# Two heads stages and two context stages of a transformer kernel paired with other side work

**Profile.** One profiled execution on the slowest core, in us unless ns is written; L12 is line 12 of the kernel. 1 busy time (PEld: TensorE's weight loads), 2 busy tenths in 40 slices (PEclk: granted clock), 3 DMA queues, 4 the chain that ended last, 5 costly groups with the idle time before them and its releaser, 6 DMA issues.

```text
span 1353.5 us, 19411 instructions
## 1 busy us (share of the span) xinstructions
PE 1085.8 (80%) x6344; PEld 656.0 (48%) x6344; DVE 843.3 (62%) x2302; ACT 552.7 (41%) x1128; POOL 385.4 (28%) x430
## 2 busy tenths in 40 slices
PE   4688879988769966888999989899873988199994
PEld 2245545655344642333544434365541577077873
DVE  4777548576687587776776767197572646033386
ACT  2332136332356621555566546754321523033441
POOL 3331024210455220042000200043246105744552
PEclk9998979986789975899999999999975999589997
DMA  7247629460002803032333200070013004343655
GB/s 187 70 105 133 95 84 321 78 95 0 1 1 70 153 0 48 1 48 82 60 48 48 35 14 2 1 199 1 1 40 112 1 17 119 115 126 98 211 178 191
DMA packets 63201, 107.90 MB, mean 80 GB/s; under 512 B 13433, under 2 KB 35291, under 8 KB 62816
## 3 DMA queue, kind: packets, MB, share of 16 engines
q1 hardware_dynamic: 55104, 76.61, 25.5%
q0 software_dynamic: 7680, 17.07, 3.5%
q10 hardware_dynamic: 320, 12.98, 3.0%
HBM read 74.75 MB, written 48.89 MB: 91 GB/s over the span
## 4 chain that ended last, share of the span: by engine, by line
PE 50%; DVE 25%; issue 9%; ACT 7%; another core or an unknown queue 5%; DMA 2%; POOL 1%; SPq 1%; ACTq 0%; DVEq 0%; POOLq 0%
PE psum L1047 6%; PE psum L926 4%; PE psum L712 4%; DVE mx L1793 4%; PE psum L896 4%; PE psum L948 3%; PE psum L824 3%; PE psum L1066 3%; PE psum L799 2%; DVE H L1380 2%; PE psum L810 2%; DVE small L1557 2%; PE psum L611 2%; DVE work L1570 2%
## 5 line engine op out<-in xcount | busy, mean ns | idle before, releaser
L1793 DVE TENSOR_REDUCE mx<-psum 128x1 f32<-128x512 f32 (+3 forms) x384 | 195.8, 551 | 79.6 <-PE psum L896 40.2
L799 PE MATMUL psum<-area 128*128 128x308 f32 x256 | 102.9, 489 | 26.5 <-issue 11.1
L896 PE MATMUL psum<-stack_area 96*128 96x512 bf16 (+3 forms) x288 | 98.8, 354 | 31.4 <-DVE mx L1793 26.7
L2084 POOL TENSOR_TENSOR work<-work,small 128x308 f32<-128x308 f32 x108 | 75.9, 708 | 148.3 <-DVE small L1573 148.2
L1289 ACT ACTIVATE work<-psum 128x512 f32<-128x512 f32 (+1 forms) x192 | 92.3, 527 | 58.1 <-PE psum L951 37.9
L1047 PE MATMUL psum<-area,work 128*128 x384 | 97.2, 399 | 13.6 <-issue 10.7
L948 PE MATMUL psum<-stack_area 98*128 98x512 bf16 (+3 forms) x288 | 94.0, 339 | 12.3 <-ACT work L1289 5.8
L1939 DVE TENSOR_TENSOR work<-work,psum 128x256 f32<-128x256 f32 x56 | 23.5, 419 | 126.9 <-ACT work L1326 78.4
L1289 ACT ACTIVATE HT<-psum 128x384 f32<-128x384 f32 (+2 forms) x192 | 80.8, 466 | 52.1 <-PE psum L951 34.1
L810 PE MATMUL psum<-const_tile,work 128*77 128x128 f32 x512 | 82.2, 287 | 24.2 <-ACT stack_area L1210 10.4
L2003 POOL TENSOR_SCALAR rstd<-mv 128x4 f32<-128x4 f32 (+1 forms) x26 | 6.1, 236 | 334.8 <-DVE mv L1390 280.0
(11 more groups left out here) (266 smaller groups left out, 2448.3 us busy)
## 6 DMA issues: line engine op xcount, KB each, us to landing
rows_by_slot<-in_unused_rows ACTq DMA_DIRECT2D x2, 6336.0 KB, 32.4
W<-rows_by_slot SPq DMA_DIRECT2D x48, 264.0 KB
stack_area<-parts_a0q SPq DMA_DIRECT2D x24, 128.0 KB, 4.2
stack_area<-parts_a0k SPq DMA_DIRECT2D x24, 128.0 KB, 6.5
stack_area<-parts_a1q SPq DMA_DIRECT2D x24, 128.0 KB, 4.5
stack_area<-parts_a1k SPq DMA_DIRECT2D x24, 128.0 KB, 7.0
H<-outs_by_token SPq DMA_DIRECT2D x6, 512.0 KB
area<-outs_by_token SPq DMA_DIRECT2D x6, 512.0 KB
```

The source lines that it names most:

```text
L799: done = pe.matmul(s, queries[:, g // 2 if masked else g, t * P:(t + 1) * P], keys[:, g, :, :].rearrange("p j k -> p (j k)"), start=True, ...
L896: done = pe.matmul(u.bank(k)[:, 0:cols], stack["q"][0:KSTACK, j, t * P:(t + 1) * P], stack["k"][0:KSTACK, j, half * SPAN:half * SPAN + col ...
L1793: dve.tensor_reduce(mxt[n % 2][:, j, t, half:half + 1], u.bank(k)[:, 0:cols], AX.X, ALU.max).then_inc(*u.empties(k))
L2084: pool.tensor_tensor(ex3, ex3, small[:, of_i + 4:of_i + 8].unsqueeze(2).to_broadcast([P, HPG, CTX]), ALU.mult).then_inc(ctx_prob, 1)
```

**Old kernel.**

- time, median of 3 runs: 1360.02 us (1357.59 to 1361.7)
- the profiled execution: 1354.77 us, span 1353.5 us
- mean granted TensorE clock: 0.901 of full speed
- TensorE matmul busy (PE): 1085.8 us, 80% of the span
- VectorE busy (DVE): 843.3 us, 62%
- ScalarE busy (ACT): 552.7 us, 41%
- GpSimd busy (POOL): 385.4 us, 28%
- chain that ended last: PE 50%, DVE 25%, issue 9%, ACT 7%

**Task.**

```python
# linear attention, 16 heads of 16, causal
q, k = elu(x @ Wq.T + bq) + 1, elu(x @ Wk.T + bk) + 1
kv_cum = cumsum(einsum('bhtd,bhte->bhtde', k, v), axis=2)
out = einsum('bhtd,bhtde->bhte', q, kv_cum) / max(q . cumsum(k), 1e-6)
x = x + out @ Wo.T + bo
# cross-attention with exp features
z = einsum('nshd,ed->nshe', heads_of(layernorm(x)), fm_w) + fm_b
query = concatenate([exp(z), exp(-z)])              # the same for keys and values of ctx_1024
x = x + softmax(query @ keys.T / 16) @ values @ fc_w.T + fc_b
# spline feed-forward: choose one of 64 tiles per token, small spline, layer norm
x = x + spline_ffn(layernorm(x))
# then softmax attention, masked cross-attention, mixture of experts
```

**Change tried.** The order of the stages becomes: heads of batch 0 beside the inputs of batch 1 (with an extra side step at every fourth main step); heads of batch 1 beside attention output and features of batch 0; context of batch 0 beside attention output and features of batch 1; context of batch 1 beside context output, spline chain and attention inputs of batch 0, with two side steps per main step. `linear_heads` runs its 32 items as one sequence, without a stop between groups, with the sums 3 items behind the scores and the turn one item behind the last sum. To let stages run beside each other, PSUM banks are dealt out anew (scores of the heads get four banks; features of batch 1 use the side banks), the temporary of the values moves from `work[0]` to `work[6 + b]`, the stack slots of batch 1 are swapped, and some waits are added or dropped.

```diff
-HEADS_LAG = 2
+FEATURES_LEAD = 2
+HEADS_LAG = 3
...
-        STACK_SLOTS = (0, 1, 0, 1, 1, 0, 1, 0, 1, 0, 2, 1, 0, 2, 1, 0)
+        STACK_SLOTS = (0, 1, 0, 1, 0, 1, 0, 1, 1, 0, 2, 1, 0, 2, 1, 0)
...
-        def plan_heads(b):
-            u_scores["a", b] = turns(MAIN_S, 32)
+        def plan_heads(b, others):
+            u_scores["a", b] = turns(MAIN_S + others, 32)
...
+        def plan_features(b, banks):
+            u_out["a", b], u_ln["b", b], u_features[b] = turns(banks, 8), turns(banks, 4), turns(banks, GROUPS * SPANS + 2)
...
-        plan_heads(0)
-        plan_after_heads(0)
-        plan_heads(1)
-        plan_after_heads(1)
+        plan_heads(0, MAIN_T)
+        plan_heads(1, SIDE)
+        plan_features(0, MAIN_T)
+        plan_context(0, "b")
+        plan_features(1, SIDE)
+        plan_context(1, "b")
...
+        HEAD_ITEMS = GROUPS * TILES
+        HEADS_STEPS = HEAD_ITEMS + HEADS_LAG + 3
+
+        def last_of_half(item):
+
+            if 0 <= item < HEAD_ITEMS and item % TPS == TPS - 1:
+                return item // TILES, item % TILES // TPS
...
# in_order, the same for every engine
-            advance(e["linear_heads"](0), other)
-            advance(chain(pause(1), e["attention_out"](0, "a"), e["feature_inputs"](0), e["context"](0, "b")), other)
+            advance(e["linear_heads"](0), other, extra_every=4)
             drain(other)
+            for b, main in ((0, e["linear_heads"](1)), (1, e["context"](0, "b"))):
+                other = chain(e["attention_out"](b, "a"), e["feature_inputs"](b))
+                advance(main, other, FEATURES_LEAD)
+                drain(other)
             e["between"]("linear")
             other = chain(e["context_out"](0, "b"), e["spline"](0), e["attention_inputs"](0))
-            advance(chain(e["linear_heads"](1), pause(1), e["attention_out"](1, "a"), e["feature_inputs"](1), e["context"](1, "b")), other)
+            advance(e["context"](1, "b"), other, extra_every=1)
             e["between"]("contexts")
             drain(other)
             e["between"]("softmax")
...
# TensorE
+                for n in range(HEADS_STEPS):
+                    if n < HEAD_ITEMS:
+                        g, t = n // TILES, n % TILES
...
+                        if t == 0:
+                            pe.wait_ge(stack_landed[slot].sem, 16 * STACK_DMAS * loads_by["a", b, g])
+                        pe.wait_ge(*score.vacant(n))
...
+                    m = n - HEADS_LAG
+                    if 0 <= m < HEAD_ITEMS:
...
+                        pe.wait_ge(*score.empty(m))
+                        a = work[m % 4]
...
+                    if last := last_of_half(m - 1):
+                        g, c = last
+                        pe.wait_ge(*heads[c].empty(2 * g))
+                        head_turn(b, heads[c], 2 * g + 1, work[4 + c])
+                    yield
...
# ScalarE, context
+                        elif q == 0 and (phase, b) == ("b", 0):
+                            act.wait_ge(*u_scores["a", 1].full(HEAD_ITEMS - 1))
...
# VectorE, linear_heads
-                if b:
-                    dve.wait_ge(*u_ctx_turn["b", 0].full(31))
...
+                    if last := last_of_half(n - HEADS_LAG - 2):
+                        g, c = last
+                        head_norm(b, g, c, heads[c], 2 * g + 1, DEN_EPS)
...
# VectorE, context
-                if not masked:
-                    dve.wait_ge(value_done, b + 1)
-                elif b == 0:
+                if b:
+                    dve.wait_ge(*u_ctx_turn[phase, 0].full(count - 1))
+                elif masked:
                     dve.wait_ge(weighted_done, 12 * len(GROUP_ORDER))
                 else:
-                    dve.wait_ge(*u_ctx_turn["e", 0].full(count - 1))
+                    dve.wait_ge(linear_summed, BATCH * HEAD_ITEMS)
+                    for heads in u_heads["a", 1]:
+                        dve.wait_ge(*heads.full(2 * GROUPS - 1))
...
# SyncE
-                if (phase, b) == ("a", 1) and slot == 0:
-                    sp.wait_ge(ctx_summed, 8)
...
                     if g + 1 < GROUPS:
                         load_stacks("a", b, g + 1)
-                    yield from pause(TILES + HEADS_LAG)
+                    elif b == 0:
+                        load_stacks("a", 1, 0)
+                    yield from pause(TILES)
+                yield from pause(HEADS_STEPS - HEAD_ITEMS)
...
                 if where == "linear":
-                    load_stacks("a", 1, 0)
```

More of the change, by code:

```diff
@@ L458, in plan_context @@
             u_ctx_sum[phase, b] = turns((4, 5), 8 if phase == "b" else 4, ())
[L460 to L463, removed]
         def plan_spline(b):
@@ L666, in linear_heads @@
                 score, heads, state = u_scores["a", b], u_heads["a", b], u_state[b]
[L667 to L702, removed]
@@ new lines, in linear_heads @@
+                for n in range(HEADS_STEPS):
+                    if n < HEAD_ITEMS:
+                        g, t = n // TILES, n % TILES
+                        slot = slot_of["a", b, g]
+                        stack = stacks[slot]
+                        if t == 0:
+                            pe.wait_ge(stack_landed[slot].sem, 16 * STACK_DMAS * loads_by["a", b, g])
+                        pe.wait_ge(*score.vacant(n))
+                        for j in range(HPG):
+                            done = pe.matmul(score.bank(n)[:, j * P:(j + 1) * P], stack["k"][0:KSTACK, j, t * P:(t + 1) * P],
+                                             stack["q"][0:KSTACK, j, t * P:(t + 1) * P], start=j == 0, stop=True, skip_group_check=True)
+                        done.then_inc(*score.fills(n))
+                    m = n - HEADS_LAG
+                    if 0 <= m < HEAD_ITEMS:
+                        g, t = m // TILES, m % TILES
+                        c, q = t // TPS, t % TPS
+                        bank = heads[c].bank(2 * g)
+                        if q == 0:
+                            pe.wait_ge(*heads[c].vacant(2 * g))
+                        if t:
+                            if g == 0:
+                                pe.wait_ge(*state.empty(t - 1))
+                            pe.matmul(bank[:, q * P:(q + 1) * P], states[b][:, t - 1, g * P:(g + 1) * P], qfeats[b][:, g // 2, t * P:(t + 1) * P],
+                                      start=q == 0, stop=False, skip_group_check=True)
+                        pe.wait_ge(*score.empty(m))
+                        a = work[m % 4]
+                        for j in range(HPG):
+                            done = pe.matmul(bank[j * STRIP:(j + 1) * STRIP, q * P:(q + 1) * P], vaug[b][:, t, g * HPG + j, :],
+                                             a[:, j * P:(j + 1) * P], start=t == 0, stop=True, skip_group_check=True)
+                        done.then_inc(linear_summed, 1)
+                    if last := last_of_half(m - 1):
[3 more added lines that the diff above has]
+                    yield
@@ L1143, in linear_heads @@
                 heads = u_heads["a", b]
[L1144 to L1151, removed]
+                for n in range(HEADS_STEPS):
+                    if last := last_of_half(n - HEADS_LAG):
+                        g, c = last
+                        if g:
+                            act.wait_ge(*heads[c].full(2 * g - 1))
+                        elif b:
+                            act.wait_ge(*u_heads["a", 0][c].full(2 * GROUPS - 1))
+                        head_copy(heads[c], 2 * g, work[4 + c], (linear_summed, b * HEAD_ITEMS + n - HEADS_LAG + 1))
+                    yield
             def attention_out(b, phase):
@@ L1183, in feature_inputs @@
                 act.wait_ge(value_signed, b + 1)
-                act.activation(vx["b", b][0:CTX, :, :].rearrange("p h e -> p (h e)"), work[0][0:CTX, :], ACT.Exp).then_inc(value_done, 1)
+                act.activation(vx["b", b][0:CTX, :, :].rearrange("p h e -> p (h e)"), work[6 + b][0:CTX, :], ACT.Exp).then_inc(value_done, 1)
                 yield
@@ L1475, in linear_heads @@
                 score, heads = u_scores["a", b], u_heads["a", b]
-                if b:
-                    dve.wait_ge(*u_ctx_turn["b", 0].full(31))
[L1478 to L1490, removed]
+                for n in range(HEADS_STEPS):
+                    if n < HEAD_ITEMS:
+                        before = b * HEAD_ITEMS + n - 3
+                        dve.wait_ge(*score.full(n))
+                        if before > 0:
+                            dve.wait_ge(linear_summed, before)
+                        dve.tensor_tensor(work[n % 4][:, :].rearrange("p (j n) -> p j n", j=HPG), score.bank(n).rearrange("p (j n) -> p j n", j=HPG),
+                                          const("causal01").unsqueeze(1).to_broadcast([P, HPG, P]), ALU.mult).then_inc(*score.empties(n))
+                    if last := last_of_half(n - HEADS_LAG - 2):
+                        g, c = last
+                        head_norm(b, g, c, heads[c], 2 * g + 1, DEN_EPS)
+                    yield
```

(4 more changed lines are left out.)

**Effect.** Change in run time: +1.3%.

The changed kernel takes 1378.16 us (median of 10 runs, 1371.87 to 1381.92) against 1359.7 us (median of 10 runs) of the kernel before: ratio 1.0133, 95% interval [1.011, 1.0155]. The change makes the kernel slower by 1.3%, clear of the spread of the runs.

A forecast was written before the change was run, and what follows sets the result against it. TensorE was taken to bound the kernel nearly everywhere the change acts. Stages of 64 + 69 + 143 = 276 us against 294.6, with 4 us from heads, gave some 22 less, cut to 20: 1340 us, between 1316 and 1360.

The forecast's parts named there:

- Heads 1 beside features 0: New stage: four head groups about 43 us plus 24.9 of TensorE is 68, less stops and low clock: 64 us.
- Context 0 beside features 1: New stage: context's 50.8 us, with 40.1 of VectorE, plus 15.2 of VectorE from the features: about 69 us.
- Context 1 beside the spline chain with its tail: Last new stage: 115 us if TensorE filled as beside matmul work; serial chain and bare tail make it 143 us.
- The bare tail: Behind context 1: about 19 of 99 chain steps, the split features, with stores and first stack load bare; within 143 us.
- The way to the other side: Chain squeezed from 107 steps of company into 40 stretches context 1 to some 170 us: 1363 us; slower given 0.15.
- 4 us from heads as one sequence: Heads of batch 0: losing the stop at each group's end, 0.85 us and more eight times, saves about 4 us.

The follow-up runs named there:

- the heads alone: Kernel before, but heads 1 run by themselves and the first 40 spline chain steps of batch 0 follow by themselves: 1392.32 us, ratio 1.0257.

**Why the prediction was wrong.**

The prediction expected 1340 us, faster by 20; the kernel takes 1378, slower by 18. The step that failed is the pairing of context 1 with the spline chain: it was to take 143 us with everything behind it, and took 182.3.

**The main cause.** The new order hides less work than the old one, at two places. A context beside the spline chain saves 2.1 us against the two in sequence, where heads beside the chain had saved 23.0. And the load of the first softmax stack, which had lain beside context items, now stands bare: TensorE waits 11.55 us for it, and 1.80 before. The 34.4 us that heads and context 0 now hide beside the features do not make up for it.

The whole account, in us: run one after another, the pieces are heads 1 46.2 (51.6 measured alone, less a 5.4 wait for a stack), features 36.0 (measured for batch 0 and taken for batch 1 too), context 49.8 (50.8 for batch 0), spline chain up to the split features of the next attention 96.3, split features 26.9, and the store and load of the first softmax stack 12.3. The old order put heads, features, context, chain, split features and that load into one stretch of 210.0 us, where one after another they would take 267.5: it hid 57.5. Of these, 23.0 lie in the 77.5 us with the heads (46.2 and 54.3 of chain), and 34.5 behind, where features and a context stood beside the rest of the chain, the split features and the load. The new order hides 22.6 in heads beside features (82.2 as 59.6), 11.8 in context 0 beside features 1 (86.8 as 75.0), 2.1 in context 1 beside the chain (146.1 as 144.0), and hardly anything of the split features and the load: 36.5. The difference is 21.0; the softmax stage begins later by 21.9, of which 1.2 come from the heads of batch 0.

**Step by step.**

- *Heads 1 beside features 0, forecast 64 us:* 59.6 measured. The mechanism was right, TensorE as the bound (busy 54.4 us), and the size a little better.
- *Context 0 beside features 1, forecast 69 us:* 75.0. VectorE's work was as forecast (40.1 and 15.2 are 55.3; busy 54.8), but it is idle for the other 20.2 us. The two terms of the forecast, 50.8 of context and 15.2 of VectorE, add up to 66.0; the other 3 came from no row.
- *Context 1 beside the spline chain with its tail, forecast 143 us:* this is the step that failed. It takes 144.0 + 26.7 + 11.6 = 182.3 us: the pairing alone used up the whole 143, and the split features and the load came on top. The forecast took a context to overlap with the chain as it had with matmul work: it scaled 103 us of TensorE by a stretch where a context had filled TensorE (50.9 of 54.3 us) to 115, where that ratio gives 110, and added 28 for latencies and the tail. But that stretch paired the context with the split features, which are matmuls; the spline chain is a row of dependent small operations, and 49.8 us of context and 96.3 of chain add up to 146.1, of which 144.0 were left side by side. TensorE's busy time was not 103 us either, but 129.9 (106.8 and 23.1), at a clock of 0.66 in the pairing. With the context first and the chain behind it, the kernel took 1379.0 us (one run), the same as side by side. With three chain steps per context step, so that the tail lay beside the context, it took 1375.6.
- *The bare tail:* it was foreseen, but the load was not given a size. With the context output of batch 1, 14 us of matmuls that were due anyway, put into the wait for the first stack, the kernel took 1366.7 us: 11.4 back, about the whole wait, of the 18.5 us that the kernel is slower.
- *The way to the other side* (the chain, squeezed into fewer steps of company, stretches context 1 to some 170 us; time 1363): up to the last split features the stage took 170.7 us, but not for that reason. With nothing beside it the chain took 96.3 us, and at three of its steps per context step, instead of two, the two stages added up again (129.9 us reckoned, 130.8 measured). Its price left out the bare load.
- *4 us from heads as one sequence:* nothing. The stops were to be eight of 0.85 us and more, which would be 6.8; in the kernel before TensorE stood at only four of the eight turns, for 2.26 us once and 0.85 three times, 4.8 in all. Heads 0 took 60.9 us as a sequence and 59.7 in groups: two stops of 0.17 and 0.85 were left, and TensorE waited 4.7 us in one place for VectorE's masking of the state of batch 1. With the heads as a sequence in the old order of stages, the time was 0.9988 [0.9957, 1.002] of the kernel before.

**Why heads hide behind the chain and a context does not.** Both stand beside the chain in the same in-order programs. A first difference is where the spline's choice, which VectorE makes twice per batch, waits for ScalarE's exponential and for GpSimd's product. The rows are VectorE's in the first of the two choices (start, us, instruction, idle before and what ended it). In the kernel before, with heads beside it:

```profile
294.89 0.20 DVE L1635 TENSOR_SCALAR area<-area 128x64 f32<-128x64 f32 x1 [1.30 <-ACT area L1233]
...
298.73 0.69 DVE L1485 TENSOR_TENSOR work<-psum,const_tile 128x512 f32<-128x512 f32 x1
300.10 0.62 DVE L1651 TENSOR_TENSOR area<-area,ffn_rows 128x448 f32<-128x448 f32 x1 [0.68 <-POOL area L2095]
```

In the changed kernel, with a context beside it, and the rows of GpSimd between them:

```profile
342.20 0.20 DVE L1648 TENSOR_SCALAR area<-area 128x64 f32<-128x64 f32 x1 [2.51 <-ACT area L1247]
...
345.71 1.12 POOL L2097 TENSOR_TENSOR work<-work,small 128x308 f32<-128x308 f32 x1 [5.24 <-DVE small L1586]
346.80 1.16 POOL L2108 TENSOR_TENSOR area<-area,small 128x448 f32<-128x448 f32 x1
...
348.00 0.63 DVE L1664 TENSOR_TENSOR area<-area,ffn_rows 128x448 f32<-128x448 f32 x1 [1.71 <-POOL area L2108]
```

And with the chain alone:

```profile
377.88 0.20 DVE L1648 TENSOR_SCALAR area<-area 128x64 f32<-128x64 f32 x1 [2.91 <-ACT area L1247]
...
382.14 0.63 DVE L1664 TENSOR_TENSOR area<-area,ffn_rows 128x448 f32<-128x448 f32 x1 [1.27 <-POOL area L2108]
```

Alone, VectorE waits 1.27 us for GpSimd's product. With heads beside it one mask operation fills half of that, and 0.68 us are left. With a context the wait grows to 1.71 us: GpSimd first divides the context's item (at 345.71 us), for which VectorE has just given the sum, and takes the chain's product after that (at 346.80). This agrees with the Trainium skill, PSUM — Partial Sum Buffer, section "Engine vs sequencer instructions", which says that the queues of ScalarE, VectorE and GpSimd are strictly first in, first out. Over both choices the two kinds of wait come to 3.1 us with heads, 5.8 alone and 7.1 with a context. That is a small part of the 23.0 us.

The larger waits lie between TensorE and VectorE. A product of scores of the context waits until VectorE has read the item two before it out of its PSUM bank, and VectorE waits for the scores; the operations of the chain stand between the two in both programs. The rows give what waited, for what, us in total, times, and the longest. In the changed kernel, TensorE while the spline chooses (337.0 to 378.9 us), and VectorE during the spline's table lookup behind it (to 402.0 us):

```profile
PE psum L810 <- DVE work L1583: 11.1, 6, 2.5
DVE small L1570 <- PE psum L810: 19.7, 5, 5.2
```

And both in the whole of the context alone:

```profile
PE psum L810 <- DVE work L1583: 1.1, 2, 0.6
DVE small L1570 <- PE psum L810: 9.5, 6, 4.6
```

Such waits do not add up to a time, as other engines work meanwhile. Over the whole stage VectorE's idle time is 48.8 us side by side (95.2 busy of 144.0) and 9.7 + 41.3 = 51.0 us apart: the waits are not filled. Heads ask VectorE for one mask per tile and a normalisation per half, and GpSimd for nothing (0.00 us busy in the heads alone). That a context adds its own waits between the engines is read from these rows; it was not tried on its own, for instance with the context's division moved to another engine. How the 23.0 us divide among these waits stays open.

**The low clock.** The granted clock of the stage was 0.66; the chain alone had 0.64, so it came with the chain and not with the pairing. With unneeded matmuls in TensorE's waits it was 0.87, and the stage took 141.3 us instead of 144.0, the kernel 1375.7. So raising it in this way gave little back. What the clock alone costs is not shown by this, since the unneeded matmuls are busy for 38.4 us themselves. It costs something in the table lookup, where TensorE is busy throughout with the lookup and items of the context: from the first to the last product of the lookup 21.4 us at a clock of 0.50, and 17.6 us at 0.83 with the unneeded matmuls in it.

**What to carry to other kernels.**

Before two stages are paired, run each alone and ask what each waits for: a stage that waits across VectorE, ScalarE and GpSimd hid much matmul work such as heads (23 us here, of 46), and hardly another stage that waits across the same engines (2 us of 146). Busy times of engines, added up per stage, say little there: 103 us of TensorE were reckoned, and 144 were measured with 27 more behind. The heads cost half their time beside the serial chain (23.2 us on top of its 54.3), so what taking them away to another place could gain was small, and what then stands at the chain's end without company, such as a store and a load, shows in full (11.6 us).

**What the runs showed of the hardware.**

TensorE's granted clock stayed at 0.50, its lower level of 1.2 GHz, from 379.0 to 402.0 us of the changed kernel, although the records, whose ends are modelled, show it busy in all of these 23.0 us (spline table lookup and context items). In the 42 us before it had been busy 25.2 us at a clock of 0.56. The rows give window, length, busy us (and records) of TensorE, its weight loads, VectorE, ScalarE and GpSimd, granted clock, DMA share and GB/s:

```profile
337.00:379.00 42.00, 25.19 (x88) 12.59 (x86) 30.82 (x84) 16.06 (x34) 10.93 (x13) 0.56 0.00 1
379.00:402.00 23.00, 23.00 (x57) 12.27 (x58) 5.64 (x17) 8.80 (x26) 2.80 (x4) 0.50 0.00 0
```

With four unneeded bf16 products of 128x512 per context item, nearly the same two stretches had clocks of 0.87 and 0.84. The second is shorter (17.8 us), in part because it ends with the last product of the lookup and the one above some 1.7 us behind it:

```profile
337.00:379.20 42.20, 28.35 (x132) 14.59 (x130) 30.84 (x84) 16.32 (x34) 11.16 (x13) 0.87 0.00 1
379.20:397.00 17.80, 17.78 (x69) 9.46 (x70) 5.32 (x16) 8.36 (x26) 2.80 (x4) 0.84 0.00 0
```
